# Rotary embedding without a swap matmul, table-scaled, in the first stage of a routed attention kernel

**Profile.** The page is one execution under the profiler, slowest core; times in us unless marked ns, Lnnn a source line. Parts: engine busy times, 40 slices in busy tenths (PEclk is TensorE's granted clock), DMA queues, the critical chain, the costliest instruction groups (busy, mean ns, idle before and its releaser), DMA issues. The chain is left out here.

```text
span 1536.0 us, 39431 instructions
## 1 busy us (share of the span) xinstructions
PE 1443.9 (94%) x13111; PEld 469.8 (31%) x13111; DVE 1241.6 (81%) x2687; ACT 1269.0 (83%) x1574; POOL 370.8 (24%) x429
## 2 busy tenths in 40 slices
PE   6997999999999899989999899989999999999999
PEld 3553222222222222222222222222222322222226
DVE  5777888888888788878888788878887888888803
ACT  4553169999999899989999799989998999988991
POOL 5986026200110021100110031001110211004661
PEclk9998579999999999999999999999999999999999
DMA  6535201411322112211221132222221132114443
GB/s 221 178 124 159 58 2 20 96 46 46 67 67 49 38 48 59 56 44 53 61 68 46 48 67 67 49 51 50 54 60 31 53 67 63 36 32 125 63 71 117
DMA packets 86151, 104.16 MB, mean 68 GB/s; under 512 B 30853, under 2 KB 69397, under 8 KB 85154
## 3 DMA queue, kind: packets, MB, share of 16 engines
q1 hardware_dynamic: 67616, 67.93, 17.2%
q0 software_dynamic: 13584, 29.44, 8.6%
q10 hardware_dynamic: 4722, 3.90, 0.9%
HBM read 71.93 MB, written 24.42 MB: 63 GB/s over the span
## 5 line engine op out<-in xcount | busy, mean ns | idle before, releaser
L1199 ACT ACTIVATE probs<-st_ps 128x1024 f32<-128x1024 f32 x1024 | 1017.8, 1038 | 30.2 <-PE st_ps L1423 14.3
L1226 DVE TENSOR_REDUCE chunk_max<-wide_ps 128x1 f32<-128x512 f32 x1276 | 847.2, 685 | 176.7 <-PE wide_ps L1409 165.7
L1438 PE MATMUL o_ps<-probs,vh 128*32 128x256 f32 x8192 | 662.2, 395 | 35.2 <-issue 17.5
L1423 PE MATMUL st_ps<-q_st,k_st 51*128 51x512 f16 x2048 | 639.9, 386 | 0.0
L1409 PE MATMUL wide_ps<-k_st,q_st 48*128 48x512 f16 x1276 | 466.4, 395 | 10.4 <-DVE chunk_max L1226 4.6
L1165 ACT ACTIVATE apart_abs<-wide_ps 128x512 f32<-128x512 f32 x384 | 232.9, 606 | 130.1 <-PE wide_ps L1409 106.9
L1409 PE MATMUL wide_ps<-f_st,q_st 48*128 48x512 f16 x768 | 303.0, 396 | 8.8 <-DVE chunk_max L1226 6.9
L1438 PEld LDWEIGHTS o_ps<-probs,vh 128*32 128x32 f32 x8192 | 162.0, 108 | 390.7 <-issue 332.7
L1232 DVE CUSTOM_DVE_ANT_0 fold_sum<-wide_ps,apart_abs 128x512 bf16<-128x512 f32 x384 | 261.3, 681 | 5.4 <-PE wide_ps L1409 3.2
L1409 PEld LDWEIGHTS wide_ps<-k_st,q_st 48*128 48x128 f16 x1276 | 115.4, 93 | 324.6 <-issue 201.8
L1103 POOL COPY vh<-v_sb 128x256 f32<-128x256 f32 x32 | 12.6, 398 | 800.1 <-ACT o_acc L1185 797.0
(11 more groups left out here) (140 smaller groups left out, 774.1 us busy)
## 6 DMA issues: line engine op xcount, KB each, us to landing
q_st<-qk_parts SPq DMA_DIRECT2D x192, 64.0 KB, 2.7
k_st<-qk_parts SPq DMA_DIRECT2D x192, 64.0 KB, 2.7
qk_parts<-parts SPq DMA_DIRECT2D x16, 512.0 KB, 2.9
ffn_sorted<-y_tile SPq DMA_DIRECT2D x40, 128.0 KB, 2.0
xn<-xn_sb SPq DMA_DIRECT2D x8, 512.0 KB, 4.0
o_t<-o_acc SPq DMA_DIRECT2D x128, 32.0 KB
rden_t<-rden SPq DMA_DIRECT2D x32, 128.0 KB, 2.6
v_sb<-in_L_attn_x_dram SPq DMA_DIRECT2D x4, 1024.0 KB, 9.3
```

The lines of the kernel that those rows point to most:

```text
L1199: nc.scalar.activation(probs[kt % P_BUFS][:, half * (L // 2):(half + 1) * (L // 2)], st_ps[half][:], ACT.Exp, scale=scale).then_inc(exp_do ...
L1226: nc.vector.tensor_reduce(maxima[:, qt, j:j + 1], wide_ps[k % WIDE][:], AX_X, ALU.max).then_inc(wide_read, 1)
L1423: mm = nc.tensor.matmul(st_ps[half][:, c * 512:(c + 1) * 512].rearrange("p (c q) -> p c q", c=2), k_st[u][HALF:HALF + RA, kt * P:(kt + 1) ...
L1438: last = nc.tensor.matmul(o_ps[VW * c:VW * (c + 1), half * OQ:(half + 1) * OQ], vh[u][:, kt, :], probs[kt % P_BUFS][:, q:q + OQ], start=(k ...
```

**Old kernel.**

| | before |
|---|---|
| time, median of 3 runs (lowest to highest) | 1536.85 us (1535.1 to 1539.82) |
| the profiled execution's own time / its span | 1537.77 us / 1536.0 us |
| busy: PE, DVE, ACT, POOL | 1443.9, 1241.6, 1269.0, 370.8 us |
| granted TensorE clock, mean over the span | 0.968 |
| from 20 to 140 us: PE busy | 117.9 of 120 us |
| the same stretch: DVE, ACT, POOL busy | 86.8, 66.2, 102.8 us |
| from 150 to 200 us: granted clock | 0.50 |
| last instruction of DVE in stage A (L771) begins | 147.98 us |
| largest group: exponentials L1199 | 1024 of 1038 ns |

**Task.**

```python
xn = layernorm(x)
qkv = xn @ w_qkv + b_qkv                      # split into q, k, v per head
q, k = apply_rope(q), apply_rope(k)           # [t1*cos - t2*sin, t1*sin + t2*cos]
w = softmax(q @ (k / 4).T)                    # t1, t2: the two halves of a head
attn = (w @ v) @ w_out + b_out
idx = argmax(xn @ sign(tile_sigs).T)          # one expert per token
ffn = xn @ W[idx] + b[idx]
out = x + attn + ffn
```

**Patch.**

- The columns of `w_qkv` for q and k are reordered on loading, so that each of the four blocks of 128 holds one half (first or second) of all 16 heads. The partner half of block `m` is block `m`+1 or `m`-1, on the same partitions, and the swap matmul goes. The stack loads read the two halves of a head from two places.
- VectorE makes both products from PSUM, adding the bias on the way; the sum or difference is written over the cosine product, in a ring of four buffers. The scales of q and k are put into the cosine and sine tables by ScalarE, for one batch, which both batches use.
- ScalarE takes v out of PSUM without bias; the bias of v is taken through `w_out` into the output bias, once.
- High and low parts are made two steps later; x's normalised group is stored before the parts of the group ahead of it; the first head's stacks are loaded one group earlier.
- Three tiles are searched at the end of stage A in place of one; the waits for the last stores move into stage B.

```diff
-EARLY = 1
+EARLY = 3
...
# sync
+                if G + 1 < 2 * BODIES:
+                    store_x(G + 1)
...
-            for g in range(2):
-                sp.wait_ge(xn_out[g], 16 * BODIES)
-                sp.wait_ge(parts_out[g], 16 * PARTS * BODIES)
-                sp.wait_ge(fold_out[g], 16 * PARTS * KD * B)
...
# scalar
+            def scale_tables(G):
+
+                own = slice(G * GROUP, (G + 1) * GROUP)
+                for a in range(2):
+                    for table in (cos_sb, sin_sb):
+                        last = nc.scalar.activation(table[:, a, own], table[:, 1, own], ACT.Copy, scale=qk_scale[:, a * KD:a * KD + 1])
+                last.then_inc(tables_scaled, 1)
...
-            def add_bias(i, s):
-                n, m = i * BODY + s, s % MB
-                act.wait_ge(qk_mm, n + 1)
-                act.wait_ge(swap_mm, n + 1)
-                act.wait_ge(qcos_done, n + 1)
-                nc.scalar.activation(qk_sb[s % 2][:], qk_ps[s % 2][:], ACT.Identity, bias=bqk[:, m:m + 1],
-                                     scale=qk_scale[:, m:m + 1]).then_inc(qk_done, 1)
+            def take_v(i, s):
+                n = i * BODY + s
+                act.wait_ge(v_mm, n + 1)
+                nc.scalar.copy(v_sb[:, bass.ds(n, 1), :].rearrange("p a d -> p (a d)"), v_ps[s % 2][:, 0:D])
+                nc.scalar.copy(gate[:, n, :], v_ps[s % 2][:, D:VN]).then_inc(v_done, 1)
...
             def step(i, s):
-                if exists(i, s):
-                    add_bias(i, s)
+                if exists(i, s - 1):
+                    take_v(i, s - 1)
                 if s % MB == 0 and group_exists(i, s + 2 * MB):
                     load_x(i, s + 2 * MB)
                 if s % MB == 3 and group_exists(i, s + MB):
                     copy_xt(i, s + MB)
-                if exists(i, s - 2):
-                    hi_part(i, s - 2)
-                if folds(i, s - 3):
-                    fold_hi(i, s - 3)
+                if exists(i, s - 4):
+                    hi_part(i, s - 4)
+                if folds(i, s - 5):
+                    fold_hi(i, s - 5)
                 if s % MB == 0 and group_exists(i, s + MB):
                     std_dev(i, s + MB)
                 if s % MB == 1 and group_exists(i, s + MB):
                     normalise_x(i, s + MB)
+                if s % MB == 1 and group(i, s) + 1 < GROUPS:
+                    scale_tables(group(i, s) + 1)
...
# gpsimd
-                nc.gpsimd.tensor_tensor(qcos[s % 2][:], qk_sb[s % 2][:], cos_sb[:, bass.ds(G * GROUP, GROUP)],
-                                        ALU.mult).then_inc(qcos_done, 1)
...
             def step(i, s):
-                if exists(i, s):
-                    cos_product(i, s)
-                if folds(i, s - 2):
-                    fold_keys(i, s - 2)
-                if exists(i, s - 2):
-                    lo_part(i, s - 2)
-                if folds(i, s - 3):
-                    fold_lo(i, s - 3)
+                if folds(i, s - 4):
+                    fold_keys(i, s - 4)
+                if exists(i, s - 4):
+                    lo_part(i, s - 4)
+                if folds(i, s - 5):
+                    fold_lo(i, s - 5)
...
# vector
+            def products(i, s):
+                n, G, m = i * BODY + s, group(i, s), s % MB
+                if m == 0 and G < GROUPS:
+                    dve.wait_ge(tables_scaled, G + 1)
+                dve.wait_ge(qk_mm, n + 1)
+                if n >= MB:
+
+                    dve.wait_ge(lo_done, n - MB + 1)
+                    dve.wait_ge(roped_done, n - MB + 4)
+                own = bass.ds(G % GROUPS * GROUP, GROUP)
+                nc.vector.scalar_tensor_tensor(qcos[m][:], qk_ps[m][:], bqk_raw[:, m:m + 1], cos_sb[:, m // KD, own],
+                                               ALU.add, ALU.mult).then_inc(qcos_done, 1)
+                nc.vector.scalar_tensor_tensor(qsin[m][:], qk_ps[m][:], bqk_raw[:, m:m + 1], sin_sb[:, m // KD, own],
+                                               ALU.add, ALU.mult).then_inc(qsin_done, 1)
+
             def rope_sum(i, s):
...
+                n, m = i * BODY + s, s % MB
+                other, sign = (m + 1, ALU.subtract) if m % 2 == 0 else (m - 1, ALU.add)
+                dve.wait_ge(qcos_done, n + 1)
+                dve.wait_ge(qsin_done, n + 1 + (m % 2 == 0))
+                nc.vector.tensor_tensor(qcos[m][:], qcos[m][:], qsin[other][:], sign).then_inc(roped_done, 1)
...
                 if exists(i, s - 1):
-                    take_v(i, s - 1)
-                    rope_sum(i, s - 1)
+                    products(i, s - 1)
+                if exists(i, s - 3):
+                    rope_sum(i, s - 3)
...
             bodies(dve, step)
+            dve.wait_ge(late_in, 16 * LATE)
+            nc.vector.tensor_copy(bv_wide[:], bv_col[:].unsqueeze(2).broadcast_to([P, KD, P])).then_inc(bias_spread, 1)
             route()
+            dve.wait_ge(bias_mm, 1)
+            nc.vector.tensor_tensor(bout_row[:], bout_row[:], v_ps[0][:, 0:D], ALU.add)
             for r in range(EARLY * QC):
...
# tensor
-                if exists(i, s - 2):
-
-                    pe.wait_ge(qk_done, i * BODY + s - 1)
+                if exists(i, s - MB):
+
+                    pe.wait_ge(qsin_done, i * BODY + s - MB + 1)
...
-            def swap_halves(i, s):
-                pe.wait_ge(qk_done, i * BODY + s + 1)
-
-                pe.wait_ge(qsin_done, i * BODY + s + 1)
-                nc.tensor.matmul(sw_ps[s % 2][:], swap_sb[:], qk_sb[s % 2][:], start=True, stop=True).then_inc(swap_mm, 1)
```

More of the change, by code:

```diff
@@ L83, in build_tables @@
     cos, sin = np.cos(angles), np.sin(angles)
-    heads = P // DH
-    rope = np.stack([np.tile(np.concatenate([cos, cos]), (heads, 1)),
-                     np.tile(np.concatenate([-sin, sin]), (heads, 1))]).astype(np.float32)
+    rope = np.stack([np.tile(cos, (H, 1)), np.tile(sin, (H, 1))]).astype(np.float32)
     ident = np.eye(P, dtype=np.float32)
[L89 to L92, removed]
     rank = np.arange(T, 0, -1, dtype=np.float32)[None, :]
@@ L101, in build_tables @@
     units = np.array(SHIFT_UNITS, np.float16)[:, None].repeat(L, 1)
-    own = (np.arange(P)[:, None] // DH == np.arange(P // DH)[None, :]).astype(np.float32)
-    own_head = np.concatenate([own] * KD + [own * np.float32(DH ** -0.5)] * KD, 1)
+    own = (np.arange(P)[:, None] // (DH // 2) == np.arange(H)[None, :]).astype(np.float32)
+    own_head = np.concatenate([own, own * np.float32(DH ** -0.5)], 1)
     token_id = (np.arange(P)[:, None] + P * np.arange(TILES)[None, :]).astype(np.int32)
-    return rope, ident, swap, rank, dispatch, token_id, units, own_head
+    return rope, ident, rank, dispatch, token_id, units, own_head
 def routed_attention_kernel(nc, x, w_qkv, b_qkv, w_out, b_out, sigs_t, ffn_w, ffn_b,
-                            bqk_cols, rope, ident, swap, rank, dispatch, token_id, units, own_head, out):
+                            wqk_cols, bqk_cols, bv_cols, rope, ident, rank, dispatch, token_id, units, own_head, out):
     parts_dram = nc.dram_tensor("qk_parts", (PARTS, 2 * D, TOKENS), F16, kind="Internal").ap()
@@ L138, in routed_attention_kernel @@
         ident_h = keep("ident_h", [P, P], F16)
-        stage_a(nc, x, w_qkv, b_qkv, w_out, b_out, sigs_t, bqk_cols, rope, ident, swap, rank, dispatch, token_id,
+        xn_out, parts_out, fold_out = ([top.enter_context(nc.semaphore(f"{name}{i}")) for i in range(2)]
+                                       for name in ("xn_out", "parts_out", "fold_out"))
+        stage_a(nc, xn_out, parts_out, fold_out, x, w_qkv, b_qkv, w_out, b_out, sigs_t, wqk_cols, bqk_cols, bv_cols, rope, ident, rank, dispatch, token_id,
                 units, own_head, parts_dram, fold_dram, xn_dram, v_sb, onehot, ident_sb, ident_h, wout_sb, bout_row, dispatch_sb,
@@ L163, in folded, with load_stacks, rows @@
     return qt % 4 != 0
-def load_stacks(sp, parts_dram, fold_dram, q_st, k_st, f_st, signal, row, b):
+def load_stacks(sp, parts_dram, fold_dram, q_st, k_st, f_st, signal, h, b):
+    def rows(dram, a, which, h, cols):
+        return dram[a, which * D:(which + 1) * D].rearrange("(e h d) n -> e h d n", e=2, h=H)[:, h, :, cols]
     for first in (0, HALF):
@@ L170, in load_stacks @@
             to = slice(first + r * DH, first + (r + 1) * DH)
-            sp.dma_start(q_st[to, :], parts_dram[qa, bass.ds(row, DH), b * L:(b + 1) * L]).then_inc(signal, 16)
-            sp.dma_start(k_st[to, :], parts_dram[ka, bass.ds(row + D, DH), b * L:(b + 1) * L]).then_inc(signal, 16)
+            own = slice(b * L, (b + 1) * L)
+            sp.dma_start(q_st[to, :], rows(parts_dram, qa, 0, h, own)).then_inc(signal, 16)
+            sp.dma_start(k_st[to, :], rows(parts_dram, ka, 1, h, own)).then_inc(signal, 16)
             if first == 0:
-                sp.dma_start(f_st[to, :], fold_dram[ka, bass.ds(row, DH), b]).then_inc(signal, 16)
```

(144 more changed lines are left out.)

19 lines of the change are left out of this document (3 added, 16 removed).

**Predicted.** TensorE was taken to pace the first stage before, VectorE plus a late buffer slot after, at about 14 us a group. With an even tail, 1537 less 5.5 us gave 1531.5 us, range 1521 to 1543.

**Effect.** The kernel now needs 0.84% more time.

| | before | after |
|---|---|---|
| time, median (lowest to highest) | 1539.07 us (1535.1 to 1539.93) | 1551.33 us (1550.06 to 1555.6) |
| ratio to before, 95% interval | | 1.0084 (1.0065 to 1.0102) |
| span of the profiled execution | 1536.0 us | 1548.3 us |
| TensorE busy, 20 to 140 us | 117.9 us | 93.2 us |
| end of the last rotary sum | 142.4 us | 139.2 us |

What follows compares the result with a forecast made beforehand.

Steps and rivals of the forecast that it cites:

- the attention loop behind it is untouched: Attention loop after the first stage: unchanged, so a microsecond won before the first search counts in full.
- TensorE paces the first stage, then VectorE with a wait does: First stage: TensorE sets 14.6 us a group before; afterwards VectorE's 12 us of work plus a latency.
- A slot that comes free late, once a group: First stage, sum buffers: free some 2.5 us late once a group, 2.5 us later still in two or three groups.
- So a group takes about 14 us, and the stage gains 5 to 6 us: First stage, eight groups: about 14 us each after the change, against 14.6 us before; gain 5 to 6 us.
- The tail is even: End of first stage: two more tiles cost VectorE 5.3 us, bias 0.7 us; the next stage saves some 2.7 us a tile.
- The rival named: First stage: late slot costs 5 us in every group, groups take 16.5 us or more, about 1550 us; slower 0.15.

**Why the prediction was wrong.**

**What set the outcome.** The change is slower because the loads of each head's q, k and folded keys, which it had to reshape since a head's two halves now lie apart in DRAM, run on two of sixteen DMA engines: share 0.13 at 52 GB/s, where it was 0.5 at 120 GB/s. With the rows taken as eight pairs in place of two halves, and nothing else, the change took 1539.69 us, 1.0001 of the kernel before (0.9986 to 1.0015). With only that shape of load put into the kernel before, it took 1560.03 us, 1.0139 (1.0121 to 1.0157).

The Trainium skill, page "DMA: Bandwidth & Descriptors", section "Why a DMA increments its semaphore by 16 and not by 1", says that a transfer uses the largest number of engines up to 16 that divides the slowest dimension of both sides, dimensions of size 1 left out. By that rule an outer count of 2 in DRAM gives two engines; the trace agrees (share 0.13, and 2/16 is 0.125).

**How slow loads became lost time.** Loads of later heads have slack; with the small transfers of the second head put ahead of them, and the loads as slow as ever, the time was 1541.06 us, 1.0008 (0.9992 to 1.0024). The price is paid by what follows in the same queue. The fifteen loads took 3.1 us longer to issue, the store of the reciprocals of the softmax sums landed after 13.1 us in place of 5.5 us, and SyncE waited for it. So it issued the shift rows, the row maxima that the next head needs, at 290.0 in place of 279.2 us, and TensorE stood 12.5 us in place of 1.8 us. Only the second head has such a wait: there SyncE has first waited 22 us for the token list, until 260.9 us (260.3 us before), and starts its round late. The wait in its queue, in the change (us in total, times, longest):

```profile
SPq L1062 <- DMA token_of_row<-id_sb,id_place: 22.0, 1, 22.0
```

**The step that failed: "the attention loop behind it is untouched".** The prediction counted microseconds up to the first exponential and put the rest at nothing. The loop's arithmetic was untouched, but its loads were not: the change itself says that they read the two halves of a head from two places. By the two traces all of the loss lies there: the loop begins 0.8 us later, and the second head ends 12.5 us later.

**TensorE paces the first stage, then VectorE with a wait does: right in kind.** TensorE's busy time from 20 to 140 us fell from 117.9 to 93.2 us. VectorE is busy for 87.3 us of that stretch and waits for nearly all the rest, 30.8 us for the buffers of the sums, which GpSimd's low part sets free, and 0.9 us for the first tables. So VectorE's work alone isn't the limit; the work and this wait together are.

**A slot that comes free late, once a group: right in kind, too small.** Forecast were 2.5 us a group and 2.5 us more where ScalarE scales tables. Cosine products of the change on VectorE, one of a group with tables and two of the next group without (start us, us; idle time before and what ended it in brackets):

```profile
63.02 0.75 DVE L659 SCALAR_TENSOR_TENSOR qcos<-qk_ps,bqk_raw,cos_sb 128x512 f32<-128x512 f32 x1 [4.80 <-POOL parts L572]
...
77.32 0.75 DVE L659 SCALAR_TENSOR_TENSOR qcos<-qk_ps,bqk_raw,cos_sb 128x512 f32<-128x512 f32 x1 [2.32 <-POOL parts L572]
...
84.12 0.75 DVE L659 SCALAR_TENSOR_TENSOR qcos<-qk_ps,bqk_raw,cos_sb 128x512 f32<-128x512 f32 x1 [1.11 <-POOL parts L572]
```

Each of the three groups with tables loses 4.8 us, near the 5 us forecast; those without lose 2.3 and 1.1 us, together 3.4 us rather than 2.5 us, and the last 20 us of the stage 6.0 us. Normalisations of two groups after tables stand 16.9 and 17.3 us apart, later ones 14.2 to 14.7 us, against a forecast of about 14 us for all.

**"So a group takes about 14 us, and the stage gains 5 to 6 us": doesn't follow, and wasn't there.** The terms given, 12 us of work and 2.5 us of lateness a group and 2.5 us more in two or three groups, add up to 121 to 124 us for eight groups, which is more than the 117 us of before. Measured from the first product to the end of the last sum it was 118.3 us before and 116.9 us in the change, and 118.2 to 119.2 us in the three variants of the change that were run. Up to the last sum the change gained 3.2 us, of which 1.8 us are a first product that begins earlier; the three variants gained 0.9 to 1.6 us.

**"The tail is even": wrong too.** Three tiles in place of one took VectorE 8.2 us in place of 2.7 us, near the price forecast. But the next stage gave back only 2.4 to 2.6 us of the 5.4 us forecast: from the end of the first stage to the first exponential it took 52.5 to 52.7 us in the three traces with three tiles, and 55.1 us in the kernel before and in the change with its loads in eight pairs and one tile. Why two tiles are worth so little there stays open. In the times the loss is too small to tell: with the loads in eight pairs, one tile in place of three took 1538.27 us against 1539.69 us.

**The rival named, a late slot of 5 us in every group, at about 1550 us,** came near the measured 1551.33 us, which lies above the range of 1521 to 1543 us, but by chance: the first stage didn't lose anything up to its last sum, and mending the loads alone brought the time back to that of before. What had been forecast for the change without its loads was 5.5 us of gain; measured with the loads in eight pairs it is none, within 0.15% either way. In the traces the first stage gained some 1 to 3 us up to its last sum, and the tail took them back.

**What to carry to other kernels.**

When a change moves data to another layout, price every load and store that reads it, on the far side of the kernel too: look at the outermost count of its access pattern, and at the DMA share in a stretch where only that transfer runs. A slow bulk load in slack still costs time if a small transfer with no slack stands behind it in the same queue; put the small one first. Ordering the rows so that the larger count is outermost cost one line here and gave back 12 us. And add the terms of a forecast up: here they came to more than the time that they were to replace.

**What the runs showed of the hardware.**

- Sixteen rows of 4 KB, loaded as two halves of eight (outer count 2), ran at a DMA share of 0.13 and 52 GB/s; as eight pairs, at a share of 0.3 and some 85 GB/s, with the issue, 0.65 us for 64 KB, as the likely limit; as one block of sixteen, at about 0.5 and 120 GB/s, where the issue, 0.42 us for 64 KB, is the likely limit too.
- The issue itself became longer: 0.42 us for one block, 0.59 us for two halves, 0.65 us for eight pairs. No run here separates the causes of that.
- After some 8 us with no work on any compute engine, TensorE's matmuls from 290 to 300 us ran at a granted clock of 0.50, and the clock was back at 0.98 over the next 10 us.
